# Two f16 halves for h and the down weight, scans dealt singly, and decays ahead of the copies

## The edit

The halves: the down weight is kept as an f16 high part and an f16 rest, as the gate and up weights are already, and so is h. The weight is multiplied into a staging buffer, copied to f16 by ScalarE, and subtracted by GpSimd or VectorE. h is written to PSUM, copied to f16 by ScalarE (`h_high`), and subtracted by VectorE (`low_part`). The down product is six f16 products of 512 columns a tile. The scans: a duo has five parts on VectorE in place of three, each scan by itself, and around a tile's steps one scan stands where two stood. The decays: in the mamba stages the first pair of a duo stands ahead of the copy of the convolution's input, the second behind it; in the feed-forward stages one pair stands on each side of the tanh. PLAN deals the 128 duos anew.

```diff
-    (1, 1): (0, [0, 1, 1, 1, 1, 1, 1, 1, 1, 1, 1, 1, 1, 1]),
-    ("m", 1): (1, [2, 1, 1, 1, 1, 1, 1, 1], [1, 1]),
-    (1, 2): (1, [1, 1, 1, 1, 1, 1, 1, 1, 1, 1, 1, 1, 0, 0]),
-    ("g", 0): (1, [0, 1, 1, 1, 1, 1, 0, 0]),
-    ("m", 2): (1, [2, 1, 1, 1, 1, 1, 1, 1], [1, 1]),
-    (2, 0): (1, [1, 1, 1, 1, 1, 1, 1, 1, 1, 1, 1, 1, 1, 0]),
-    ("g", 1): (1, [0, 1, 1, 1, 1, 1, 0, 0]),
-    (1, 3): (2, [1, 1, 1, 1, 1, 1, 1, 1, 1, 1, 1, 1, 1, 1]),
-    ("m", 3): (1, [1, 0, 1, 0, 1, 0, 0, 0], [0, 0]),
+    (1, 1): (0, [0, 0, 1, 1, 1, 1, 1, 1, 1, 1, 1, 1, 0, 1]),
+    ("m", 1): (1, [1, 1, 1, 1, 1, 1, 1, 1], [1, 0]),
+    (1, 2): (1, [1, 1, 1, 1, 1, 1, 1, 1, 1, 1, 1, 1, 0, 1]),
+    ("g", 0): (1, [0, 1, 1, 1, 1, 0, 0, 1]),
+    ("m", 2): (1, [1, 1, 1, 1, 1, 1, 1, 1], [1, 0]),
+    (2, 0): (1, [1, 1, 1, 1, 1, 1, 1, 1, 1, 1, 1, 1, 1, 1]),
+    ("g", 1): (1, [0, 1, 1, 1, 1, 0, 0, 1]),
+    (1, 3): (1, [1, 1, 1, 1, 1, 1, 1, 1, 1, 1, 1, 1, 0, 1]),
+    ("m", 3): (1, [1, 1, 1, 1, 1, 1, 1, 1], [1, 0]),
     (2, 1): (0, [0, 1, 1, 1, 1, 1, 1, 1, 1, 1, 1, 1, 1, 1]),
-    ("g", 2): (1, [0, 1, 1, 1, 1, 1, 0, 0]),
-    (2, 2): (1, [1, 1, 1, 1, 1, 1, 1, 1, 1, 1, 1, 1, 0, 0]),
+    ("g", 2): (1, [0, 1, 1, 1, 1, 0, 0, 1]),
+    (2, 2): (1, [1, 1, 1, 1, 1, 1, 1, 1, 1, 1, 1, 0, 0, 1]),
...
-        wd = sb("wd", [P, IT, H])
+        wd = sb("wd", [P, 2, IT, H], F16)
...
-        hT = hT_f[:, :].rearrange("p (s t) -> p s t", s=2)
+        hT = hT_f[:, :].bitcast(F16).rearrange("p (s h t) -> p s h t", s=2, h=2)
...
-                    up_low(0, 0)
-                    up_low(1, 1)
-                    for i in range(2, IT // 2):
-                        up_low(i, 0)
+                    up_low(0, 0, 0)
+                    up_low(1, 1, 1)
+                    for i in range(IT // 2 - 2):
+                        up_low(i + 2, i * 2 + 2, 0)
+                        down_low(i, i * 2 + 3, 1)
+                    for i in (IT // 2 - 2, IT // 2 - 1):
+                        down_low(i, IT // 2 + i, (IT // 2 + i) % 2)
...
+            def down_low(i, n, b):
+                g.wait_ge(prep_hi[1], n + 1)
+                nc.gpsimd.tensor_tensor(wd[:, 1, i * 2 + 1, :], stg_w[b][:, 1, 0:H], wd[:, 0, i * 2 + 1, :], ALU.subtract).then_inc(prep_lo[1], 1)
...
-            def decay():
+            def decay(s):
 
                 d = decayed[0]
                 c, p, jj, h = place(d)
-                if p == 0 and h == 0:
+                if s == 0 and p == 0 and h == 0:
                     act.wait_ge(mx_s, DT * c + 2 * jj + 2)
-                for s in range(2):
-                    if d:
-                        act.wait_ge(scan_s, 2 * d + s - 1)
-                    for i in range(QN):
-                        ins = nc.scalar.activation(dA[s][:, i, :], delta2[:, c % 2, 2 * jj + s, :], ACT.Exp,
-                                                   scale=a_sb[:, p, 2 * jj + s, QN * h + i:QN * h + i + 1])
-                    ins.then_inc(dA_s, 1)
-                decayed[0] += 1
-                load_bc()
+                if d:
+                    act.wait_ge(scan_s, 2 * d + s - 1)
+                for i in range(QN):
+                    ins = nc.scalar.activation(dA[s][:, i, :], delta2[:, c % 2, 2 * jj + s, :], ACT.Exp,
+                                               scale=a_sb[:, p, 2 * jj + s, QN * h + i:QN * h + i + 1])
+                ins.then_inc(dA_s, 1)
+                if s:
+                    decayed[0] += 1
+                    load_bc()
...
+            def down_high(i, n, b):
+                for s in range(2):
+                    act.wait_ge(prep_mul[s], n + 1)
+                    nc.scalar.activation(wd[:, 0, i * 2 + s, :], stg_w[b][:, s, 0:H], ACT.Copy).then_inc(prep_hi[s], 1)
...
+                def h_high(n):
+                    act.wait_ge(h_s, IT * f + n + 1)
+                    if n >= 2:
+                        act.wait_ge(down_s, (IT - 1) * f + n - 1)
+                    elif f:
+                        act.wait_ge(acc_s, TT * f)
+                    nc.scalar.activation(hT[:, n % 2, 0, :], gu[n % 2][:, 1, :], ACT.Copy).then_inc(hhi_s, 1)
+
                 def half(n):
-                    duos(min(tiles[n], 1))
+
+                    if tiles[n]:
+                        decay(0)
                     tanh(n // 2, n % 2)
+                    if tiles[n]:
+                        decay(1)
+                    h_high(n)
                     duos(max(tiles[n] - 1, 0))
...
+                            if tiles[j]:
+                                decay(0)
                             conv_in(j)
-                            duos(tiles[j])
+                            if tiles[j]:
+                                decay(1)
+                            duos(max(tiles[j] - 1, 0))
...
-            def scan(d, s):
+            def scan(d, s, i):
...
-                dve.wait_ge(dA_s, 2 * d + s + 1)
-                for i in range(QN):
-                    init = carry[:, j, lo + i:lo + i + 1] if c % PER_BATCH else 0.0
-                    ins = nc.vector.tensor_tensor_scan(st[:, s, i, :], dA[s][:, i, :], wbuf[:, 2 * h + s, i, :], init, ALU.mult, ALU.add)
-                ins.then_inc(scan_s, 1)
+                if i == 0:
+                    dve.wait_ge(dA_s, 2 * d + s + 1)
+                init = carry[:, j, lo + i:lo + i + 1] if c % PER_BATCH else 0.0
+                ins = nc.vector.tensor_tensor_scan(st[:, s, i, :], dA[s][:, i, :], wbuf[:, 2 * h + s, i, :], init, ALU.mult, ALU.add)
+                if i == QN - 1:
+                    ins.then_inc(scan_s, 1)
...
+            def down_low(i, n, b):
+                dve.wait_ge(prep_hi[0], n + 1)
+                nc.vector.tensor_tensor(wd[:, 1, i * 2, :], stg_w[b][:, 0, 0:H], wd[:, 0, i * 2, :], ALU.subtract).then_inc(prep_lo[0], 1)
...
-                    if not (isinstance(it, int) and it == 0):
-                        dve.wait_ge(down_s, (IT - 1) * f + 2 * it + s - 1)
-                    elif f:
-                        dve.wait_ge(acc_s, TT * f)
-                    nc.vector.scalar_tensor_tensor(hT[:, s, :], tbuf[:, s, :], 0.5 * SH / (SX * SW) ** 2, gu[s][:, 1, :],
+                    nc.vector.scalar_tensor_tensor(gu[s][:, 1, :], tbuf[:, s, :], 0.5 * SH / (SX * SW) ** 2, gu[s][:, 1, :],
                                                    ALU.mult, ALU.mult).then_inc(h_s, 1)
 
+                def low_part(it, s):
+                    n = IT * f + 2 * it + s
+                    dve.wait_ge(hhi_s, n + 1)
+                    nc.vector.tensor_tensor(hT[:, s, 1, :], gu[s][:, 1, :], hT[:, s, 0, :], ALU.subtract).then_inc(hlo_s, 1)
+
                 def half(n):
 
-                    parts(min(3 * tiles[n], 1))
-                    a_part(n // 2, n % 2)
-                    parts(min(3 * tiles[n], 1))
-                    h_part(n // 2, n % 2)
-                    parts(max(3 * tiles[n] - 2, 0))
+                    it, s = divmod(n, 2)
+                    parts(min(DUO * tiles[n], 1))
+                    a_part(it, s)
+                    h_part(it, s)
+                    parts(min(DUO * tiles[n], 1))
+                    low_part(it, s)
+                    parts(max(DUO * tiles[n] - 2, 0))
...
-                    def gate_up_down(i):
-                        multiply(i + 1, 0)
+                    def with_weights(i, width, low_0, low_1):
+
+                        multiply(i + 1, 0, width)
                         a_part(i, 0)
                         h_part(i, 0)
-                        gate_low(i + 2, 0)
-                        multiply_down(i, i + 1, 1)
+                        low_0()
+                        low_part(i, 0)
+                        multiply(i + 1, 1, H)
                         a_part(i, 1)
                         h_part(i, 1)
-
-                    last = IT // 2 - 1
+                        low_1()
+                        low_part(i, 1)
+
+                    gate_up, last = KH * 256, IT // 2 - 1
                     for b in range(2):
-                        multiply(0, b)
-                        gate_low(b, b)
-                    gate_up_down(0)
-                    for i in range(1, last - 1):
-                        gate_up_down(i)
-                    multiply_down(last - 1, last, 0)
-                    for n in (2 * last - 2, 2 * last - 1):
-                        half(n)
-                    multiply_down(last, last, 1)
+                        multiply(0, b, gate_up)
+                        gate_low(b, b, b)
+                    for i in range(last - 1):
+                        with_weights(i, gate_up, lambda: gate_low(i + 2, i * 2 + 2, 0), lambda: down_low(i, i * 2 + 3, 1))
+                    with_weights(last - 1, H, lambda: down_low(last - 1, 2 * last, 0), lambda: down_low(last, 2 * last + 1, 1))
...
-                    parts(min(3 * tiles[n], 1))
+                    parts(min(DUO * tiles[n], 2))
                     gate(n // 2, n % 2)
-                    parts(min(3 * tiles[n], 1))
```

(87 more changed lines are left out.)

1 line of the change is left out of this document (removed).

## The computation

```python
x = x + 0.5 * ffn(layernorm(x))      # int4 weights, one float scale per group of 128 inputs
x = x + mamba(layernorm(x))
x = x + 0.5 * ffn(layernorm(x))      # the same weights again

def ffn(x):                          # H = 512, I = 1792
    return (silu(x @ Wg.T) * (x @ Wu.T)) @ Wd.T

def mamba(x):                        # D = 1024, N = 16 states, R = 32
    u, gate = split(x @ W_in.T)
    u = silu(causal_conv4(u) + conv_b)
    dt, B, C = split(u @ Wx.T)       # each rms-normed
    delta = softplus(dt @ Wdt.T + dt_bias)
    # step by step over the tokens of a batch:
    state = exp(delta[..., None] * A) * state + (delta * u)[..., None] * B[:, None, :]
    y = einsum('bdn,bn->bd', state, C) + u * D_param
    return (y * silu(gate)) @ W_out.T
```

## Baseline

| | before |
|---|---|
| median of 3 runs | 1017.04 us (1015.71 to 1018.46) |
| profiled execution: time, span | 1014.49 us, 1012.7 us |
| TensorE busy | 834.4 us (82%) |
| VectorE busy | 705.4 us (70%) |
| GpSimd busy | 674.7 us (67%) |
| ScalarE busy | 417.7 us (41%) |
| down products (L1099), busy | 221.6 us |
| a multiplication to a or h on VectorE (L891), mean | 410 ns |
| GpSimd's three operations of a duo (L401, L412, L419), mean | 2356, 1268, 1269 ns |
| VectorE waits for decays (L558 ahead of L813) | 45.0 us |

### One profiled run, no edit

The page is one execution under the profiler, slowest core; times in us unless marked ns, Lnnn a source line. Parts: engine busy times, 40 slices in busy tenths (PEclk is TensorE's granted clock), DMA queues, the critical chain, the costliest instruction groups (busy, mean ns, idle before and its releaser), DMA issues. The chain is left out here.

```text
span 1012.7 us, 12711 instructions
## 1 busy us (share of the span) xinstructions
PE 834.4 (82%) x4296; PEld 579.1 (57%) x4296; DVE 705.4 (70%) x1298; ACT 417.7 (41%) x1010; POOL 674.7 (67%) x450
## 2 busy tenths in 40 slices
PE   3897799858389986856997879959899787999798
PEld 2665676537356653654655546638666545666565
DVE  5872648859678886776987879954399878972212
ACT  5421654437454342656443344426554424431100
POOL 3210049979979986796999959974399986970000
PEclk9998779959669998986999889969799897999899
DMA  9984220105110033421012411004111250004000
GB/s 311 330 268 172 81 85 1 43 18 159 33 42 31 12 114 94 128 80 44 1 43 73 129 48 42 1 14 143 54 42 42 62 167 1 1 1 146 1 1 21
DMA packets 45377, 78.02 MB, mean 77 GB/s; under 512 B 4448, under 2 KB 19040, under 8 KB 45312
## 3 DMA queue, kind: packets, MB, share of 16 engines
q1 hardware_dynamic: 40704, 60.43, 19.2%
q10 hardware_dynamic: 4608, 16.78, 4.9%
HBM read 72.87 MB, written 4.33 MB: 76 GB/s over the span
## 5 line engine op out<-in xcount | busy, mean ns | idle before, releaser
L401 POOL TENSOR_TENSOR scanbuf<-u,scanbuf 128x1024 f32<-128x1024 f32 x128 | 301.5, 2356 | 75.2 <-DVE st L813 57.7
L558 ACT ACTIVATE dA<-delta,a_sb 128x256 f32<-128x256 f32 x512 | 221.3, 468 | 227.0 <-DVE st L813 226.8
L1099 PE MATMUL acc<-wd,hT_f 128*128 128x512 f32 x448 | 221.6, 621 | 28.4 <-DVE hT_f L900 28.0
L813 DVE TENSOR_TENSOR_SCAN st<-dA,carry,scanbuf 128x256 f32<-128x256 f32 x256 | 176.6, 741 | 28.0 <-ACT dA L558 14.8
L1085 PE MATMUL gu<-xT_f,wg 128*128 128x256 f16 x1344 | 177.1, 285 | 21.8 <-DVE xT_f L790 8.1
L813 DVE TENSOR_TENSOR_SCAN st<-dA,scanbuf 128x256 f32<-128x256 f32 x256 | 160.7, 680 | 49.1 <-ACT dA L558 30.2
L1085 PEld LDWEIGHTS gu<-xT_f,wg 128*128 128x128 f16 x1344 | 136.1, 102 | 97.0 <-issue 69.7
L1085 PE MATMUL gu<-xT_f,wu 128*128 128x256 f16 x1344 | 171.5, 279 | 0.0
L419 POOL TENSOR_TENSOR y<-y,scanbuf 128x512 f32<-128x512 f32 x128 | 162.4, 1269 | 10.9
L412 POOL TENSOR_TENSOR scanbuf<-scanbuf 128x512 f32<-128x512 f32 x128 | 162.3, 1268 | 11.1 <-DVE scanbuf L825 11.1
L825 DVE TENSOR_TENSOR scanbuf<-st,scanbuf 128x1024 f32<-128x1024 f32 x128 | 155.4, 1214 | 1.4
(11 more groups left out here) (87 smaller groups left out, 666.0 us busy)
## 6 DMA issues: line engine op xcount, KB each, us to landing
stream<-in_wstream SPq DMA_DIRECT2D x96, 256.0 KB, 2.7
scanbuf<-bc_scratch ACTq DMA_DIRECT2D x32, 512.0 KB, 4.5
stream<-diag_scratch SPq DMA_DIRECT2D x24, 256.0 KB, 2.6
scanbuf<-in_gate_q SPq DMA_DIRECT2D x6, 512.0 KB, 5.6
scanbuf<-in_gate_s SPq DMA_DIRECT2D x6, 512.0 KB, 6.7
scanbuf<-in_up_q SPq DMA_DIRECT2D x6, 512.0 KB, 7.3
scanbuf<-in_up_s SPq DMA_DIRECT2D x6, 512.0 KB, 8.3
y<-in_down_q SPq DMA_DIRECT2D x12, 256.0 KB, 4.5
```

The source lines that it names most:

```text
L401: nc.gpsimd.tensor_tensor(wbuf[:, 2 * h:2 * h + 2, :, :], u2[:, c % 2, 2 * jj:2 * jj + 2, :].unsqueeze(2).to_broadcast([P, 2, QN, T]), bcr ...
L558: ins = nc.scalar.activation(dA[s][:, i, :], delta2[:, c % 2, 2 * jj + s, :], ACT.Exp, scale=a_sb[:, p, 2 * jj + s, QN * h + i:QN * h + i ...
L813: ins = nc.vector.tensor_tensor_scan(st[:, s, i, :], dA[s][:, i, :], wbuf[:, 2 * h + s, i, :], init, ALU.mult, ALU.add)
L1099: ins = nc.tensor.matmul(acc[tt][:, :], hT[:, s, tt * P:(tt + 1) * P], tile(wd, it * 2 + s), start=starts, stop=ends)
```

## Measured

Run time went up by 0.77%.

| | before | after |
|---|---|---|
| median of 20 runs each | 1017.0 us (1012.78 to 1020.6) | 1027.24 us (1016.19 to 1029.08) |
| ratio after / before | | 1.0077, 95% interval 1.0053 to 1.0101 |
| span of the profiled execution | 1012.7 us | 1026.5 us |

The change made the kernel slower: the medians are 10.2 us apart (1.0%), the means, which the ratio compares, 0.8%. The 20 times of the changed kernel lie in two groups, 7 from 1016.2 to 1020.0 us (median 1018.9) and 13 from 1024.8 to 1029.1 us (median 1028.2); the profiled execution is one of the upper group. The lower group is close to the kernel before, so the loss is 2 us in one group and 11 in the other. TensorE's mean granted clock goes with the group: 0.908 to 0.912 in the lower one, 0.902 to 0.905 in the upper.

What follows compares the result with a forecast made beforehand. No one engine bounds the kernel (TensorE busy 82%, VectorE 70%, GpSimd 67%); the limit changes by stage. Last stage 6, first stage 3, tiles without a duo 4, plan 6: 19 us off 1017, about 998 us, range 982 to 1018.

Steps and rivals of the forecast that it cites:

- The step that failed: Feed-forward stages with scans: VectorE's added subtraction, about 0.41 us per tile (46 us in all), barely fits its gap before the first scan.
- The way to the other side: Feed-forward stages with scans: VectorE passes GpSimd's 4.95 us, 0.3 us for some 80 tiles costs 24 us, near 1032 us; slower 0.17.
- second reason: On VectorE, feed-forward tiles with scans: a longer chain tile by tile, copy on ScalarE then subtraction; no separate size or chance.
- TensorE's gain: Last feed-forward stage, without scans: f16 down product makes a tile 0.41 us shorter, 14 tiles give back about 6 us.
- The 3 us forecast for the first stage: First stage, once its loads are in: cheaper f16 down products give back perhaps 3 us more.
- the 4 us for tiles without a duo in the stages with duos: Feed-forward stages with scans: the few tiles without a duo give back some 4 us.
- The plan: Six duos move into mamba stage 3 from (1,1), mamba 1, mamba 2 and (1,3): net 6 us gained.
- The decays: Mamba stages: decays ahead of the copies start VectorE's scans earlier but delay copies TensorE waits for: no net effect.

## Afterwards

### Why the prediction was wrong

The prediction was 998 us, 19 us faster; the kernel took 1027.24 us, 10 us more than before.

**The main cause.** In the feed-forward tiles that carry a duo (a unit of scan work), VectorE became the limit. Keeping h as two f16 halves put one more VectorE instruction of 0.41 us, a subtraction, into each tile, in an order in which two other instructions stand straight behind the one that they read. Most tiles there, at 4.49 to 4.95 us before, took 5.10 or 5.17 us after, back to back on VectorE, while TensorE, for which the halves were made, waited: 76.7 us for that subtraction, where before it waited 28.0 us for h. With the subtraction left out the kernel took 1001.4 us; with all of the change but the f16 halves 1005.7 us; with the changed kernel's instructions in another order 1009.75 us. The order alone, without the subtraction, cost nothing (1005.7 against 1005.5 us with the order of before, both with the new plan and no halves); the halves in the better order cost 4 us; the halves in the order as written cost 21.6 us.

**The step that failed** is that VectorE's added subtraction "fits into its present gap in front of the first scan, barely". It set 0.41 us of work against a gap that the trace of before shows as 0.34 to 0.49 us, and counted nothing for the order. Of the gap, 0.09 us is there also where VectorE waits for nobody, so the room was some 0.33 to 0.40 us; by the starts the subtraction takes 0.33 us, so it does fit: as reordered, a tile takes 4.82 or 4.88 us, no more than GpSimd's 4.88 to 4.95. As written, VectorE's work in a tile grew by 0.61 us: 0.33 us for the subtraction and 0.28 us for the order, mainly instructions that wait for the one in front of them. That was in the diff: the change took the scans out from between a and h (the two multiplications that make h), and the h out from between the scans and the multiplication by C. The gap was also not there in all tiles. Before, 31 of 68 tiles with a duo ran at 4.49 to 4.56 us, and that is VectorE's own work, all of it or all but 0.07 us; these lost 0.6 us each, not 0.3.

**The way to the other side** that the prediction named, VectorE passing GpSimd's 4.95 us with a price of 0.3 us a tile and an end near 1032 us, is what happened, at close to that size; slower was given 17% in all. Its second reason, a longer chain of copy and subtraction, was not the cause: in the reordered kernel the subtraction starts 1.61 us after h in place of 1.00 us, and the kernel is 17.5 us faster.

**TensorE's gain** was sized right where it can be had: 0.41 us a tile was forecast for the last stage, 0.43 us was measured. The stage gave back 4 us, not 6; where the rest went is open. The 3 us forecast for the first stage did not come (89.6 to 89.7 us). Nor did the 4 us for tiles without a duo in the stages with duos: even with the subtraction left out, these six stages took 446.8 us together, against 445.5 us without the halves.

**The plan** was forecast to give 6 us net. Alone, in the kernel before, it gave 12 us; the cost of six more duos in mamba 3 was 14 us, or 2.3 us a duo, against the 4.9 us that a duo takes GpSimd; that stage had idle time on all engines (TensorE busy for 44.6 of 57.7 us, GpSimd and VectorE for 24.3). The plan also moved one duo each into (1,2) and (2,0), which the forecast left out; they grew by 0.9 and 2.4 us. In the changed kernel the same plan gave nothing by the medians: with the old plan it took 1027.9 us. There the four stages that lose duos gave back 12.7 us in place of 20.8, and mamba 3 cost 15.9 us in place of 14.0. That this comes from VectorE holding the feed-forward tiles fits the numbers and is not shown.

**The decays** ahead of the copies in the mamba stages were forecast at no net effect, and with them put back the time was the same within the spread of the runs (1003.3 against 1005.7 us, both without the halves).

The sum by the runs: 1017.0, less 12 for the plan, nothing for decays and dealing as long as the down product is f32, and 21.6 for the halves in their present order, makes 1027. Of the 21.6, another order gets 17.5 back.

Open: why the 20 times of the changed kernel fall into two groups some 9 us apart, 7 near 1019 us and 13 near 1028 us. The lower group has the higher granted clock (0.908 to 0.912 against 0.902 to 0.905), but in the changed kernel with the old plan an execution at 0.909 took 1029.4 us, so the clock alone does not sort them. The trace is of the upper group, and the amounts above go by the median. Against the lower group's median of 1018.9 us the halves cost 13.2 us and the better order gets 9.1 us back. Both groups lie above the 1001.4, 1005.7 and 1009.75 us, so the cause does not hang on them; its size does.

### What to carry to other kernels

When work is moved off a busy engine, price what the move adds on the engine that takes it, tile by tile and against that engine's free time in the fastest tiles, not in one tile with a gap: 42 us less on TensorE bought 10 us more in all, since VectorE had none to spare in 31 of 68 tiles and 0.33 to 0.40 us in the others. And price it by start-to-start times in the new order: an instruction placed straight behind the one that it reads costs more than the same instruction behind an independent one. Where an engine is full, try another order before work is taken out.

### What the runs showed of the hardware

On VectorE, an elementwise operation on 256 columns lasts 0.41 us, but an independent follower starts after 0.32 us; one that waits, by a semaphore, for its result starts after 0.44 us. For two scans followed by the multiplication that reads them the numbers are 1.30 and 1.42 us. The eight operations of a tile took 5.17 us with dependent neighbours and 4.89 us without, and the kernel 1027.24 and 1009.75 us. Without the subtraction the dependent neighbours made the tiles 4.77 or 4.83 us in place of 4.49 or 4.56, still below the 4.88 to 4.95 us that a duo takes GpSimd, and cost the kernel nothing (1005.7 against 1005.5 us).

The Trainium skill ("VectorE: DVE Perf Modes", section "Rules for kernel authors") advises, for chained VectorE operations, to minimize the op count and not the semaphores, since the pipe is drained between them regardless. The count does matter as it says: without one operation the kernel took 1001.4 us. It was not the count alone here: with the count unchanged, where the dependent ones stand was worth 17.5 us.
